# Softmax attention: six of nine part products a score, two heads' scores on 64 rows each, and another order of TensorE's work in a round

**Profile.** The page is one execution under the profiler, slowest core; times in us unless marked ns, Lnnn a source line. Parts: engine busy times, 40 slices in busy tenths (PEclk is TensorE's granted clock), DMA queues, the critical chain, the costliest instruction groups (busy, mean ns, idle before and its releaser), DMA issues. The chain is left out here.

```text
span 2618.5 us, 41823 instructions
## 1 busy us (share of the span) xinstructions
PE 2396.4 (92%) x13480; PEld 1225.5 (47%) x13566; DVE 1638.8 (63%) x2942; ACT 1456.9 (56%) x3263; POOL 782.4 (30%) x830
## 2 busy tenths in 40 slices
PE   7988999998898799999999998988998979998988
PEld 3445666664598222222222223884444554443433
DVE  5778889884433789999999962232444542445555
ACT  3572332323366378888888886655445247444444
POOL 1224656651133610000000001335544024443113
PEclk9998999998999799999999999999999889999999
DMA  5343232211276321112111002877767018666112
GB/s 166 89 131 125 87 108 92 88 56 42 76 225 182 93 37 26 16 29 34 16 34 16 5 4 66 263 240 244 245 213 248 17 34 303 222 213 172 25 39 70
DMA packets 206359, 287.36 MB, mean 110 GB/s; under 512 B 25168, under 2 KB 129104, under 8 KB 203408
## 3 DMA queue, kind: packets, MB, share of 16 engines
q1 hardware_dynamic: 187752, 234.80, 30.0%
q0 software_dynamic: 18432, 50.36, 6.3%
HBM read 176.04 MB, written 107.73 MB: 108 GB/s over the span
## 5 line engine op out<-in xcount | busy, mean ns | idle before, releaser
L3305 DVE TENSOR_REDUCE big<-psum 128x2 f32<-128x1024 f32 x512 | 603.5, 1221 | 68.3 <-PE psum L3092 66.1
L3261 ACT ACTIVATE probs<-psum 128x512 f32<-128x512 f32 x1024 | 554.9, 598 | 118.4 <-PE psum L3119 112.2
L3119 PE MATMUL psum<-big,k_ops 128*128 128x512 bf16 x947 | 294.6, 388 | 10.1 <-ACT probs L3261 8.7
L1752 PE MATMUL psum<-big,turned 128*128 x480 | 229.2, 605 | 18.5 <-ACT turned L1915 14.5
L1851 PE MATMUL psum<-big,probs 128*128 128x512 f32 x512 | 231.2, 602 | 6.3 <-DVE down_sum L2035 6.3
L3119 PEld LDWEIGHTS psum<-big,k_ops 128*128 128x128 bf16 x1024 | 81.1, 97 | 325.9 <-ACT probs L3261 241.1
L1446 ACT ACTIVATE hidden<-psum,big 128x128 f32<-128x128 f32 x480 | 136.1, 372 | 98.5 <-PE psum L1337 98.2
L1703 POOL DMA_INDIRECT big<-linear_y,linear_row x128 | 125.2, 978 | 199.8 <-PE psum L1752 126.0
L650 POOL DMA_INDIRECT linear_rows<-desk_tokens,linear_row x128 | 125.5, 980 | 193.1 <-DVE linear_row L626 111.6
L1923 ACT ACTIVATE big<-psum 128x512 f32<-128x512 f32 x240 | 139.7, 597 | 75.6 <-PE psum L1752 59.3
L3092 PE MATMUL psum<-big,w_A_or_L_A 32*128 32x512 bf16 x1024 | 159.9, 393 | 16.2 <-DVE big L3305 8.1
(11 more groups left out here) (509 smaller groups left out, 4143.0 us busy)
## 6 DMA issues: line engine op xcount, KB each, us to landing
linear_y<-big SPq DMA_DIRECT2D x240, 256.0 KB, 4.1
big<-in_experts SPq DMA_DIRECT2D x120, 322.0 KB, 4.0
big<-step_rows SPq DMA_DIRECT2D x16, 1024.0 KB, 4.7
qkv_chunks<-big SPq DMA_DIRECT2D x48, 256.0 KB, 2.3
big<-qkv_chunks SPq DMA_DIRECT2D x16, 768.0 KB, 4.5
big<-linear_rows SPq DMA_DIRECT2D x48, 256.0 KB, 3.9
big<-since_rows SPq DMA_DIRECT2D x32, 256.0 KB
big<-row_store SPq DMA_DIRECT2D x32, 256.0 KB
```

Source lines behind the costliest of these rows:

```text
L1752: pe.matmul(k.bank[bank_of(n, m)][:, :], turned[:, q % 2, t % 4, :], w["up" if r else "gate"][:, bass.ds(experts[r][t] * TB, TB)], start=T ...
L3119: pe.matmul(ring_bank(ring_at(i, m))[:, :], k_ops[:, g % 2, h, kt * P:(kt + 1) * P], q_ops[:, g % 2, i % QB, h, :], start=True, stop=True) ...
L3261: act.activation(probs[:, kt % 2, h, :], ring_bank(ring_at(i, m))[:, :], ACT.Exp, scale=SCALE).then_inc(expd.sem, 1)
L3305: dve.tensor_reduce(into, k.row_pair[hp].rearrange("p (h t) -> p h t", h=2), AX.X, ALU.max).then_inc(row_max.sem, 1)
```

**Timings so far.**

- Time before, median of 3: 2623.12 us (2615.56 to 2625.2)
- Profiled execution: 2618.5 us span
- Busy, share of the span: PE 92%, PEld 47%, DVE 63%, ACT 56%, POOL 30%
- Score matmuls L3119: from 919.8 to 1609 us; granted clock 1.00 from 960 to 1540 us
- Last row maximum L3305: starts at 1550.3 us

**Computes.**

```python
def _L1_attn_ref(x, W_in, b_in, W_out, b_out):
    NUM_HEADS = 16
    HEAD_DIM = QKV_DIM // NUM_HEADS          # 8
    scale = HEAD_DIM ** (-0.5)
    qkv = x @ W_in + b_in
...
    attn = jnp.einsum('nhqd,nhkd->nhqk', q, k) * scale
    attn = jax.nn.softmax(attn, axis=-1)
    out = jnp.einsum('nhqk,nhkd->nhqd', attn, v)
...
    return out @ W_out + b_out
```

**Modification.** Of the nine part products of a score six are kept (PRODUCTS), so that a score needs 51 rows instead of 75, and two heads lie on the rows of one tensor, from row 0 and from row 64. Scores are issued two by two; the round becomes S0 S1, row pair, S2 S3, row pair, values of the round before. The loads of the operands and of the maxima go by halves (18 instead of 12 loads a group, two instead of one for the maxima), the fill covers the keys' tensor alone, row pairs run two further ahead, and the turn of the maxima, the projection and the inversion of the sums stand at other rounds.

```diff
@@ -2727,8 +2727,8 @@
     SCALE = HD ** -0.5
     TILES_OF = KT * GH
     PAIRS_OF = 2 * GH * TPB
-    AHEAD = PAIRS_OF + 6
-    BEGUN, MORE_AT = PAIRS_OF + 3, (4, 8, 12)
+    AHEAD = PAIRS_OF + 8
...
@@ -2737,19 +2737,21 @@
     SPREAD_AT, MIX_AT, ADD_AT, INVERT_AT, NORM_AT = 13, 3, 6, 11, 14
     ROW_ITEMS = [(n, j) for kind, n, j in ITEMS if kind == "row"]
     KEYS_AT = {4: 1, 13: 2, 20: 3}
-    M_ROW = 72
-    OPERANDS, ROW_OPERANDS, STORES = 12, 24, 8
-    FIRST_OPERANDS = 3 * NB + 9
+    PRODUCTS = ((0, 0), (0, 1), (0, 2), (1, 0), (1, 1), (2, 0))
+    M_ROW = len(PRODUCTS) * HD
+    SCORE_ROWS = M_ROW + 3
+    OPERANDS, ROW_OPERANDS, STORES, QUERY_OPERANDS = 18, 24, 8, 12
+    FIRST_OPERANDS = 6 * NB + QUERY_OPERANDS
 
     q_parts, k_parts, row_parts, inverse_rows = scratch
     with ExitStack() as s:
         st = lambda name, shape, dt=F32: s.enter_context(nc.sbuf_tensor(k.fresh(name), shape, dt))
         xn = k.xn[:, :]
-        q_ops = k.big_low[:, 0:8192].bitcast(BF16).rearrange("p (b q h t) -> p b q h t", b=2, q=QB, h=GH)
+        q_ops = k.big_low[:, 0:4096].bitcast(BF16).rearrange("p (b q s t) -> p b q s t", b=2, q=QB, s=2)
         group_cols = KT * GH * 32
         as_group = lambda t: t.rearrange("p (t h m) -> p t h m", h=GH, m=32)
         v_group = [as_group(xn), as_group(k.big_low[:, 8192:8192 + group_cols])]
-        k_ops = st("k_ops", [P, 2, GH, T], BF16)
+        k_ops = st("k_ops", [P, 2, 2, T], BF16)
         row_k = [k.big_tail[:, b * (T // 2):(b + 1) * (T // 2)].bitcast(BF16) for b in range(2)]
         row_q = [k.first[:, b * (T // 2):(b + 1) * (T // 2)].bitcast(BF16) for b in range(2)]
         v_all = [t[:, :].bitcast(F32).rearrange("p (t c) -> p t c", c=P) for t in (k.rows, k.down_rows)]
@@ -2801,6 +2803,19 @@
                 return BEGUN + 2 * kt + sum(1 for at in MORE_AT if at < kt)
             return min(AHEAD + PAIRS_OF * i + 2 * kt, PAIRS_OF * STEPS)
 
+        def head_of(m):
+
+            return 2 * (m % 2) + m % GH // 2
+
+        def product_rows(half, qp, kp=0, count=1):
+
+            at = 64 * half + PRODUCTS.index((qp, kp)) * HD
+            return slice(at, at + count * HD)
+
+        def half_heads(g, half):
+
+            return slice(g * GH + 2 * half, g * GH + 2 * half + 2)
+
         def last_pair_before(i, kt):
 
             return pairs_before(i, kt) - 1
...
@@ -2809,7 +2824,7 @@
 
             return k.bank[bank_at(kind, n, j)]
 
-        TURN_AT, PROJECT_AT, LAST = 14, 11, (STEPS - 1) % 2
+        TURN_AT, PROJECT_AT, INVERT_SUMS_AT, LAST = 13, 10, 4, (STEPS - 1) % 2
         FIRST_PROJECTED = STEPS - QB
         attn = k.big_mid[:, 0:T]
         RING_OF = TILES_OF + 1
@@ -2834,7 +2849,7 @@
             else:
                 eng.wait_ge(expd.sem, expd.at(i * TILES_OF + slot - (1 if slot > TURN_SLOT and i + 1 < STEPS else 0)))
 
-        ahead = follows(k, Carve(k.big_low[:, 0:8 * TB]), later=0, banks=(1, 6), apart=6, token_bank=0, copied_later=NB) if follows else None
+        ahead = follows(k, Carve(k.big_low[:, 8 * TB:16 * TB]), later=0, banks=(1, 6), apart=6, token_bank=0, copied_later=NB) if follows else None
 
         def load_row_queries(eng, g):
 
@@ -2874,37 +2889,38 @@
                         sp.wait_ge(ones_made.sem, ones_made.at(1))
                     if g > 1:
                         sp.wait_ge(scores.sem, scores.at(TILES_OF * (g - 1) * QB - 1))
-                    heads = slice(g * GH, (g + 1) * GH)
-                    for qp in parts:
-                        r = qp * 3 * HD
-                        for kp in range(3):
-                            sp.dma_start(q_ops[r + kp * HD:r + (kp + 1) * HD, g % 2, :, :, :].rearrange("d q h t -> d q (h t)"),
-                                         q_parts[qp, :, :, heads, :].rearrange("d q h t -> d q (h t)")).then_inc(loaded[g % 2].sem, 16)
-                        sp.dma_start(k_ops[r:r + 3 * HD, g % 2, :, :].rearrange("d h t -> d (h t)"),
-                                     k_parts[:, :, heads, :].rearrange("k d h t -> (k d) (h t)")).then_inc(loaded[g % 2].sem, 16)
+                    for qp, half in ((qp, half) for qp in parts for half in range(2)):
+                        heads = half_heads(g, half)
+                        for kp in range(3 - qp):
+                            sp.dma_start(q_ops[product_rows(half, qp, kp), g % 2, :, :, :].rearrange("d q s t -> d q (s t)"),
+                                         q_parts[qp, :, :, heads, :].rearrange("d q s t -> d q (s t)")).then_inc(loaded[g % 2].sem, 16)
+                        sp.dma_start(k_ops[product_rows(half, qp, count=3 - qp), g % 2, :, :].rearrange("d s t -> d (s t)"),
+                                     k_parts[0:3 - qp, :, heads, :].rearrange("k d s t -> (k d) (s t)")).then_inc(loaded[g % 2].sem, 16)
 
                 def load_first_keys(n):
                     sp.wait_ge(kept[n % 2].sem, dma(kept[n % 2], (n // 2 + 1) * STORES))
                     if n == 0:
                         sp.wait_ge(ones_made.sem, ones_made.at(0))
                     at = slice(n * TB, (n + 1) * TB)
-                    for qp in range(3):
-                        sp.dma_start(k_ops[qp * 3 * HD:(qp + 1) * 3 * HD, 0, :, at],
-                                     k_parts[:, :, 0:GH, at].rearrange("k d h t -> (k d) h t")).then_inc(loaded[0].sem, 16)
+                    for qp, half in ((qp, half) for qp in range(3) for half in range(2)):
+                        sp.dma_start(k_ops[product_rows(half, qp, count=3 - qp), 0, :, at],
+                                     k_parts[0:3 - qp, :, half_heads(0, half), at].rearrange("k d s t -> (k d) s t")
+                                     ).then_inc(loaded[0].sem, 16)
 
                 def load_first_queries(blocks, here):
-                    for qp in range(3):
-                        for kp in range(3):
-                            at = (3 * qp + kp) * HD
-                            sp.dma_start(q_ops[at:at + HD, 0, blocks, :, :].rearrange("d q h t -> d q (h t)"),
-                                         q_parts[qp, :, blocks, 0:GH, :].rearrange("d q h t -> d q (h t)")).then_inc(here.sem, 16)
+                    for (qp, kp), half in ((product, half) for product in PRODUCTS for half in range(2)):
+                        sp.dma_start(q_ops[product_rows(half, qp, kp), 0, blocks, :, :].rearrange("d q s t -> d q (s t)"),
+                                     q_parts[qp, :, blocks, half_heads(0, half), :].rearrange("d q s t -> d q (s t)")
+                                     ).then_inc(here.sem, 16)
 
                 def put_max(i):
                     sp.wait_ge(max_out.sem, max_out.at(i))
                     if i > 0:
-                        sp.wait_ge(max_loaded.sem, dma(max_loaded, i))
-                    sp.dma_start(q_ops[M_ROW:M_ROW + 3, i // QB % 2, i % QB, :, :].rearrange("p h t -> p (h t)"),
-                                 max_rows[:, :]).then_inc(max_loaded.sem, 16)
+                        sp.wait_ge(max_loaded.sem, dma(max_loaded, 2 * i))
+                    for half in range(2):
+                        at = 64 * half + M_ROW
+                        sp.dma_start(q_ops[at:at + 3, i // QB % 2, i % QB, :, :].rearrange("p s t -> p (s t)"),
+                                     max_rows[24 * half:24 * half + 24, :]).then_inc(max_loaded.sem, 16)
 
                 def deal_sums(i):
                     sp.wait_ge(sums_out.sem, sums_out.at(i))
...
@@ -2970,14 +2986,16 @@
                     n = GH * TPB
                     pool.wait_ge(neg_made.sem, neg_made.at(i))
                     pool.wait_ge(max_turned.sem, max_turned.at(i - 1))
-                    left = neg_max[:, :]
+                    by_half = lambda t: t.rearrange("p (x a) -> p x a", x=2)
+                    left = by_half(neg_max[:, :])
                     for part in range(3):
-                        pool.tensor_copy(max_parts[:, part * n:(part + 1) * n], left)
+                        into = max_parts[:, 0:3 * n].rearrange("p (x k a) -> p x k a", x=2, k=3)[:, :, part, :]
+                        pool.tensor_copy(into, left)
                         pool.drain()
                         if part < 2:
-                            pool.tensor_tensor(max_rest[:, :], left, max_parts[:, part * n:(part + 1) * n], ALU.subtract)
+                            pool.tensor_tensor(by_half(max_rest[:, :]), left, into, ALU.subtract)
                             pool.drain()
-                            left = max_rest[:, :]
+                            left = by_half(max_rest[:, :])
                     pool.drain().then_inc(max_split.sem, 1)
 
                 def values(g):
@@ -2996,8 +3014,7 @@
                     pool.tensor_tensor(sums[:, i % 2, :], sums[:, i % 2, :], by_sum[:, :], ALU.mult).then_inc(normalised.sem, 1)
 
                 def fill_operands(b):
-                    pool.memset(k_ops[64:P, b, :, :].bitcast(F32), BF16_ONES)
-                    pool.memset(k.big_low[64:P, b * 4096:(b + 1) * 4096], 0.0)
```

(62 more changed lines are left out.)

**Effect.** The kernel now needs 2.7% more time.

The changed kernel takes 2692.51 us (median of 4 runs, 2676.27 to 2712.54) against 2621.01 us before; the ratio is 1.0272, 95% interval 1.0219 to 1.0324: slower by some 71 us. The profiled execution spans 2693.3 us at a mean granted clock of 0.944 (before 0.967).

What follows compares the result with a forecast made beforehand. It took a closed chain through S3's PSUM bank, 2.70 us a round, as the bound: +17 us, about +3 for the last rounds, under 2 for loads; about +19, shaded slightly down to 2640 us, range 2584 to 2668.

Steps and rivals of the forecast that it cites:

- The closed chain: Scores stage: S0, its exponential, S3, row pair and values in line take 2.70 us a round; +17 us over 237 rounds.
- A change between kinds of matmul: On TensorE in a scores round: each change of matmul kind estimated to cost 0.1 us within each 0.32 us.
- the 2.2 us of TensorE's work: TensorE's work left in a scores round after two scores running together take about 0.4 us from it.
- The last rounds: Last 19 rounds, without row pairs: work hosted for the next stage now stands on the chain, about +3 us.
- More operand loads ahead of the first maxima: Ahead of the first maxima: additional operand loads cost under 2 us.
- The way to the other side: Scores stage: half-row matmuls overlap row pairs, chain closes within VectorE's 2.44 us, -45 us to 2578 us; chance of faster 0.28.

**Why the prediction had the direction right and the size wrong.**

I forecast 2640 us, 17 more than the 2623.12 known then, with 2584 to 2668 as range; measured were 2692.51 against 2621.01 (+71), outside it. The main cause is TensorE's clock: the stage begins at 1.2 GHz, and with the 51-row scores the clock stays there for 107 us instead of 5, and is low for longer again in the last part. The forecast had no term for it.

- *The closed chain.* The forecast said that with the values behind S3, TensorE must stand until the exponential of S0 has freed S3's PSUM bank, and that S0, its exponential, S3, a row pair and the values follow each other in 2.70 us instead of 2.63. Right for the changed kernel: 2.71 us between S0 and the next S0, with the weights of S3 held back 0.34 us by an exponential. With the order changed and the scores left on 128 rows, one by one, a round takes 2.72 us as well, but there by a fifth change between kinds of matmul and not by a wait. Over whole steps a round takes 2.733 against 2.625 us, which is 19.0 us in the 11 steps after the first two. With the order alone all steps with row pairs lose 21 us, for a term of +17.
- *A change between kinds of matmul.* The forecast allowed 0.1 us at each. Right: a score starts 0.22 us after another of its kind, but a row pair or the values 0.32 us after a score or a row pair. The Trainium skill, "TensorEngine Tiling (Array Packing)", section Key Properties, says "Mode switching requires drain"; the trace agrees with it by this 0.10 us. The new order has five such changes in a round instead of four, and the forecast left the fifth out of the 2.2 us of TensorE's work that it expected.
- *The last rounds.* I had +3 us because work hosted for the next stage now stands on the chain. Under-sized: with the order alone the last part of the stage took 71.8 instead of 62.9 us at the same mean clock of 0.92, +9 us. Together with the 21 us above this makes the +30 us of the order alone (2650.56 us), so the direction was no luck.
- *More operand loads ahead of the first maxima.* The forecast allowed under 2 us. No loss showed: the first turn of the maxima came 3.0 us earlier than before.
- *The clock, the step that failed.* The forecast read its rows in one round at 1202 us, where the clock is 2.4 GHz, and took them for all 256 rounds; it had no term for a stage that begins at 1.2 GHz. Changing the order alone gave 2650.56 us, so the other 42 of the 71 us come with the scores on 51 rows. At 1.2 GHz a round takes 4.23 instead of 2.71 us, and the first two steps take 126.6 instead of the 89.4 us that the same order has on full rows: +37 us. In the last part the mean clock is 0.73 instead of 0.92 and it takes 86.9 instead of 71.8 us: +15 us, which I put down to the clock too, though no run held it up there. In the profiled executions the stage starts 3.8 us earlier than with the order alone and what follows it is 3.5 us shorter, which leaves 45 us of span between the two.
- *That the 51-row scores cause it* was tested from two sides. With 16 full-height matmuls ahead of the first score of the changed kernel the clock was at 2.4 GHz from the first round, the first two steps took 92.0 us and the kernel 2665.37. With the order alone and scores on 51 rows one at a time, as many matmuls in time as on 128 rows, TensorE sat at 1.2 GHz for over 1100 us with hardly a pause and the kernel took 3123.15 us. The Trainium skill, "TensorE: Matmul & The Clock Gate", section What's actually happening, says that a monitor sets the clock by how busy the PE has been. In this case the profile has TensorE busy for 172.00 of 172.00 us at a granted clock of 0.50, so its busy share didn't tell the clock.
- *The way to the other side* in the forecast was that the scores on half the rows would overlap their neighbours until VectorE is the bound, at 2578 us. It didn't come: S3 waits for the bank, and alone it gains nothing from having a partner. With the order of before the same scores do take a round from 2.62 to 2.53 us, but the low clock of the first steps and of the last part takes it back (2620.62 us against 2620.24 before the change). With 16 filling matmuls ahead of the first score as well it is 2613.45 us against 2616.36.

What stays open: why the clock rises at 1027 us and not earlier. TensorE repeats the same round before and after; the times of the changed kernel spread over 36 us (2676.27 to 2712.54), those of the order alone over 4, which fits a moment of release that differs from run to run, but I have one profile of it. Open too is what of the 51-row scores holds the clock down, the rows that a matmul takes or those with numbers in them.

**What to carry to other kernels.**

When a matmul is made smaller in rows, ask first what clock the stage starts with and whether what is left still lifts it; look at the granted clock in short stretches, not at the busy share. If the stage starts low, a few full-height matmuls ahead of it can be worth several times their cost (5.3 us of filling took 27 off the changed kernel, though only 7 off the one with the order of before). And before moving work behind a matmul that waits for a buffer, close the loop: add the latencies from that buffer's writer to its next writer, with all that now stands in line between; if this is longer than the busiest engine's share, work saved on that engine is not time saved (2.71 us a round here, with two scores made to start together). Check the other bound as well: the same order without pairs takes 2.72 us with no such wait.

**What the runs showed of the hardware that I had not expected.**

- TensorE can be busy with hardly a pause and stay at 1.2 GHz: from 920 to about 2070 us with 51-row scores one at a time, a round 4.87 us instead of 2.72 on 128 rows.
- The same rounds ran at either clock: in the changed kernel they stay at 1.2 GHz for 107 us when they begin there, and hold 2.4 GHz from the first on, for over 600 us, when 16 full-height matmuls lifted the clock ahead of them.
- The clock also fell again while TensorE worked: in the kernel with pairs in the order of before it was at 2.4 GHz from 932 to 939 us and then at 1.2 until 997 us. The engine's one pause in those 7 us was 0.66 us long.
